# Degrees' transposes at slot 44, fields four per group in the first pass, slots fetched in the second pass

**Profiler page.** The page is one execution under the profiler, slowest core; times in us unless marked ns, Lnnn a source line. Parts: engine busy times, 40 slices in busy tenths (PEclk is TensorE's granted clock), DMA queues, the critical chain, the costliest instruction groups (busy, mean ns, idle before and its releaser), DMA issues. The chain is left out here.

```text
span 8538.8 us, 104857 instructions
## 1 busy us (share of the span) xinstructions
PE 5299.2 (62%) x26204; PEld 4211.2 (49%) x26204; DVE 4858.6 (57%) x12539; ACT 3703.5 (43%) x7706; POOL 4251.9 (50%) x3512
## 2 busy tenths in 40 slices
PE   0892088888988899999799136200900384085077
PEld 0782066666767788888677025200800252053054
DVE  6101367777777677777411765137506794485398
ACT  0352267777777455555322025100500385254234
POOL 1747686665664455555576048740070224402677
PEclk9996599999999999999888568655955686597588
DMA  4673666666665455555465477657865785696586
GB/s 70 196 242 120 195 203 228 211 211 226 213 226 197 173 196 188 193 194 187 155 197 194 156 241 258 201 161 255 319 212 183 274 322 196 218 340 239 190 319 247
DMA packets 709056, 1824.72 MB, mean 214 GB/s; under 512 B 154860, under 2 KB 340466, under 8 KB 708430
## 3 DMA queue, kind: packets, MB, share of 16 engines
q1 hardware_dynamic: 532030, 1556.51, 51.9%
q0 software_dynamic: 126016, 255.86, 10.7%
q10 hardware_dynamic: 50768, 9.83, 0.9%
HBM read 945.66 MB, written 884.01 MB: 214 GB/s over the span
## 5 line engine op out<-in xcount | busy, mean ns | idle before, releaser
L1821 PE MATMUL second_ps_h<-w,second_t 128*128 128x256 f32 x3136 | 714.5, 381 | 13.7 <-ACT second_t L1883 6.7
L1517 POOL DMA_INDIRECT first_got<-sums,first_xw_in x392 | 438.9, 1120 | 435.3 <-PE first_ps_t L1543 312.7
L1821 PEld LDWEIGHTS second_ps_h<-w,second_t 128*128 128x128 f32 x3136 | 583.4, 191 | 89.3 <-issue 8.9
L1796 POOL TENSOR_TENSOR second_x<-second_h3a_out,b_all 128x1024 f32<-128x1024 f32 x98 | 232.2, 2370 | 669.5 <-DVE second_x L1932 607.8
L1105 DVE SCALAR_TENSOR_TENSOR sum_run<-sum_run,not_first_d,sum_rows 128x256 f32<-128x256 f32 x588 | 284.8, 484 | 355.0 <-ACT sum_rows L1066 282.5
L1119 PE MATMUL sum_carry<-sum_run,carry_mat_d 128*128 128x256 f32 x6 | 3.7, 715 | 744.8 <-DVEq L1108 744.8
L1589 PE MATMUL first_ps_h<-wa,first_at 128*128 128x264 f32 x1568 | 396.2, 409 | 103.7 <-DVE first_x_in L1702 96.5
L1578 PE MATMUL first_ps_h<-w,first_zt 128*128 128x256 f32 x1568 | 450.4, 410 | 0.0
L1023 POOL DMA_INDIRECT sum_rows<-h3b,loc x196 | 188.3, 961 | 480.8 <-DVEq L1076 421.4
L1589 PEld LDWEIGHTS first_ps_h<-wa,first_at 128*128 128x128 f32 x1568 | 308.9, 202 | 166.5 <-DVE first_x_in L1702 72.0
L1821 PE MATMUL second_ps_h<-wp,second_tp 128*128 128x256 f32 x1568 | 363.5, 385 | 42.3 <-DVE second_h3a_out L1910 36.8
(11 more groups left out here) (445 smaller groups left out, 16681.5 us busy)
## 6 DMA issues: line engine op xcount, KB each, us to landing
sums<-sum_run SPq DMA_DIRECT2D x112, 896.0 KB, 4.0
x<-first_x_out SPq DMA_DIRECT2D x196, 512.0 KB, 6.8
first_xw_in<-xw SPq DMA_DIRECT2D x98, 528.0 KB, 4.5
h2a<-first_h2a_out SPq DMA_DIRECT2D x98, 528.0 KB, 7.9
h2b<-first_h2b_out SPq DMA_DIRECT2D x98, 528.0 KB, 5.9
project_x<-in_x SPq DMA_DIRECT2D x98, 512.0 KB
xw<-project_rows SPq DMA_DIRECT2D x98, 512.0 KB, 3.1
first_x_in<-in_x SPq DMA_DIRECT2D x98, 512.0 KB, 5.8
```

The source lines that it names most:

```text
L1517: nc.gpsimd.indirect_dma_start(out=got[:, b, j, :], out_offset=None, in_=sums[:, :], in_offset=bass.IndirectOffsetOnAxis(ap=xw_in[:, b, j, ...
L1796: nc.gpsimd.tensor_tensor(x4[:, u, :, :], h3a_out[:, u % 2, :, :], b6_all[:, None, :].broadcast_to([P, GN, D]), ALU.add).then_inc(u6_done, 1)
L1821: last = nc.tensor.matmul(buf[:, j // 2, (j % 2) * D:(j % 2 + 1) * D], v[:, c, j * P:(j + 1) * P], w[:, c, :], start=c == 0, stop=c == 1)
```

**Starting point.**

| what | value |
|---|---|
| median of 3 runs | 8547.48 us (8543.19 to 8551.62) |
| profiled execution: its time, and its span | 8540.62 us, 8538.8 us |
| busy: TensorE, VectorE, ScalarE, GpSimd | 5299.2, 4858.6, 3703.5, 4251.9 us |
| mean transfer rate | 214 GB/s |
| opening: TensorE busy up to 700 us; GpSimd's scatters | 520.17 us into the slice 770 to 780 us |
| first pass: fetches of edge fields, last slice; VectorE's and TensorE's last work | all in the slice 2760 to 2770 us |
| second pass, 2900 to 4000 us: TensorE busy | 96.55 to 97.22% of each 100 us |
| `gat_in`, 5100 to 5400 us: GpSimd, TensorE busy | 86.3 to 86.9%, 67.2 to 70.8% |

**Task.**

```python
edge_index = jnp.stack([src, dst])
x = _layernorm(x + _L0_gnn_ref(x, edge_index, edge_weight, ...), axis=-1)        # GCN, then a two-layer MLP
x = _layernorm(x + _L1_gnn_ref(x, edge_attr_64, src, dst, ...), axis=-1)         # attention, 8 heads, edge features
x = _layernorm(x + _L2_gnn_ref(x, edge_index, ...), axis=-1)                     # two attention layers, 4 heads
x = _layernorm(x + _L3_gnn_ref(x, edge_index, edge_weight, ...), axis=-1)        # two residual GCN blocks, projection
...
deg = jax.ops.segment_sum(ew_sl, row_sl, num_segments=N)
dinv = jnp.where(deg > 0, jax.lax.rsqrt(deg), 0.0)
norm = dinv[row_sl] * ew_sl * dinv[col_sl]
```

**Change tried.** The two transposes of the source degrees move from the projection's slots 50 and 51 to 44 and 45, and ScalarE's square root from slot 54 to 47. In the first pass the fetches of edge fields come four per group from group 49 on (196 in 49 groups) in place of seven per two groups with three batches of seven after the last group. The look-up of slots (`find_slots`) moves from `gat_in`, four per group, to the second pass, two per group after the three bias adds; GpSimd's loop is unrolled there, and is a loop again in `gat_in`.

```diff
@@ place_slots
-            fetch_step, fetch_end = fetch_table(ph, "fields", edge_fields[:, :], t["edge_idx"], fields)
+            landed = [ph.gather_sem(f"fields_landed{b}") for b in range(7)]
...
+            def fetch(pool, n):
+                if n >= 7:
+                    pool.wait_ge(landed[n % 7], 16 * batch * (n // 7))
+                for c in range(n * batch, (n + 1) * batch):
+                    nc.gpsimd.indirect_dma_start(
+                        out=fields[:, c, :], out_offset=None, in_=edge_fields[:, :],
+                        in_offset=bass.IndirectOffsetOnAxis(ap=t["edge_idx"][:, c:c + 1], axis=0)).then_inc(landed[n % 7], 16)
+
             def step(pool, n):
                 if n < half:
                     scatter(pool, n)
-                elif (n - half) % 2 == 0 and (n - half) // 2 < ET // 7:
-                    fetch_step(pool, (n - half) // 4, (n - half) // 2 % 2)
+                else:
+                    fetch(pool, n - half)
 
             def end(pool):
-                for n in range((2 * half - half + 1) // 2, ET // 7):
-                    fetch_step(pool, n // 2, n % 2)
-                fetch_end(pool)
                 for b in range(7):
                     pool.wait_ge(written[b], 16 * ET // 7)
+                    pool.wait_ge(landed[b], 16 * ET // 7)
@@ find_slots
-            batch = 4
+            batch = 2
@@ opening
-                first_turn, root_at = 50, 54
+                first_turn, root_at = 44, 47
@@ second_pass
+                find_step, find_end = find_slots(ph, order[DST])
...
-                    in_slots(pool, NG, [(bias6, 3), (bias7, 8), (bias_p, 9)], U)
+                    def find(k, u):
+                        find_step(pool, group(k, u))
+
+                    straight(NG, [(bias6, 3), (bias7, 8), (bias_p, 9), (find, 0)], U)
+                    find_end(pool)
@@ slot_pass
-                if kind == "gat_in":
-                    find_step, find_end = find_slots(ph, t)
...
-                        straight(SG, [(lambda k, u: find_step(pool, U * k + u), 0), (add_bias, 0)], U)
-                        find_end(pool)
+                        in_slots(pool, SG, [(add_bias, 0)], U)
```

**Forecast.** Three stages bound differently: the opening by GpSimd's scatters waiting for the root, `gat_in` by GpSimd, the second pass by TensorE. 8547.5 - 30 - 60 + 5 gives about 8462 us, range 8432 to 8498.

**After the run.** Faster: a run takes 0.87% less time than it did.

The changed kernel takes 8478.19 us (median of 4 runs, 8461.44 to 8483.36) against 8545.33 us for the kernel before (4 runs): a ratio of 0.9913, with a 95% interval from 0.9901 to 0.9925. The profiled execution took 8474.61 us.

A forecast was written before the change was run, and what follows sets the result against it.

The forecast's parts named there:

- The slots: In `gat_in`, bound by GpSimd: without 192 slot fetches a group falls from 8.2 to about 7 us, saving about 60 us.
- The second pass: Two fetches, about 2.5 us, fit GpSimd's 6.65 us idle per group; TensorE sets the pace; 5 us charged for collisions.
- The feared way to slower: Second pass: both fetches hold VectorE for 0.94 us, 98 groups lose 184 us, kernel about 8640 us; chance of slower 0.03.
- The square root: In the opening, ScalarE's root moves seven projection slots of 4.33 us forward: 30 us less, all on the path.
- The first pass: Four fetches per group instead of seven per two groups still fit GpSimd's slot; the pipeline ends no sooner: 0 us.

**Why the prediction was right in size and wrong in one term.**

The forecast was 8462 us, with 8432 to 8498 as its range, from four terms: 30 us for the earlier square root, 60 us for `gat_in` without its slot fetches, 5 us charged for those fetches in the second pass, and 0 for the first pass. The measured 8478.19 us lies in the range, and the side was right. The range was wide enough to take in a term that was missed: by the traces the first pass cost 22.6 us and `gat_in` gave 4.5 us less than was summed, and the opening and the second pass gave back 8.8 us. The main cause of the result is the look-up of slots leaving `gat_in`: moved alone, it took the kernel from 8543.69 to 8480.36 us, and `gat_in` from 408.4 to 341.4 us.

- The slots. It was said that GpSimd bounds `gat_in`, 192 fetches of 1156 ns and their issue time standing ahead of the bias adds, and that a group would fall from 8.2 us only to about 7 because the loop over store and landing remains. A group takes 6.98 us after, ScalarE still waits 106.7 us for that store, and GpSimd now waits 220.7 us for TensorE. The stage gained 55.5 us in this trace, and 56 to 77 us in those of the five other kernels without the fetches there. Right in mechanism and nearly in size.
- The second pass. It was said that two fetches fit into GpSimd's idle 6.65 us, with 5 us for collisions. First to last sum took 1275.5 us in both traces: no cost at all. The feared way to slower, fetches that hold VectorE in its loop with the last product of a group, did not come: 173 of VectorE's four-element operations began during such a fetch, and they still took 0.16 us.
- The square root. Seven slots of 4.33 us were said to be 30 us, all on the path. In the trace the root moved by 33.6 us and the first pass began 33.8 us sooner; between two kernels that differ in the root alone the medians differ by 23.5 us, the first scatters by 29.3. Right, within what traces of the same code differ by.
- The first pass. The step that failed was: "four per group in place of seven per two groups still fit GpSimd's slot. I count 0." They do fit; GpSimd waits for TensorE before its gathers in most groups. But the sum looked only at GpSimd's load, not at what else its stream does to VectorE. The prediction did name a held VectorE as its danger, but in the second pass and by the fetches; in the first pass it is GpSimd's add that holds. The four fetches shift the bias add of 2.37 us onto VectorE's operations of four elements with two inputs, which then last up to 2.95 us and not 0.16, and the product that waits for VectorE starts later. The pass became 22.6 us longer, up to the start of the next phase. Putting seven per two groups back alone took the changed kernel from 8478.19 to 8456.85 us. That the adds' place is the cause was shown by exchanging the order of adds and fetches, with nothing else changed: 36 groups of the pass fell from 631.4 to 593.9 us, the small operations from 71.7 to 34.9 us, and the kernel to 8383.58 us.

VectorE's extra time does not make the whole loss. Over the 36 groups in the pass's second half, the changed kernel has 9 us more of busy VectorE than the one with seven fetches per two groups put back (462.1 against 453.0 us), and 10 us more of busy TensorE (561.9 against 551.5) for the same matmuls, on the 17 us. One product shows most of it: TensorE idles 6.7 us more in front of it (52.2 against 45.5 us), and it takes 8.4 us more itself (155.8 against 147.4). The second part comes with TensorE's clock. In the changed kernel this product of 16 matmuls took 5.49 us when it came after an idle 2.02 us, behind a multiplication that was held for 2.85 us; the next one, with no idle time in front, took 3.73 us. Timeline of both, and the granted clock (the column after POOL) of the stretches around them:

```profile
2128.96 5.49 PE L1595 MATMUL first_ps_h<-wa,first_at 128*128 128x264 f32 x16 [2.02 <-DVE first_x_in L1708]
...
2146.10 3.73 PE L1595 MATMUL first_ps_h<-wa,first_at 128*128 128x264 f32 x16
```

```profile
2129.00:2134.00 5.00, 5.00 (x15) 3.99 (x16) 4.67 (x15) 1.17 (x3) 3.78 (x5) 0.66 0.43 95
...
2146.00:2150.00 4.00, 4.00 (x23) 3.43 (x22) 3.83 (x14) 3.16 (x8) 2.88 (x3) 1.00 0.28 57
```

A share of 0.66 means that this stretch was run partly at the lower of the two levels, 1.2 GHz in place of 2.4. Here the wait for a held VectorE cost twice, once as idle time and once in the product behind it. Neither part was tried alone.

**What to carry to other kernels.**

When work is moved within an engine's program, ask not only whether the engine has room but what its next instruction will then run beside. In these traces GpSimd's add of 2.37 us held VectorE's operations with two inputs in SBUF (the engines' working memory) until it ended, an operation of 0.16 us for up to 2.95 us. It did not hold the statistics (0.41 to 0.43 us beside the add) or the reciprocals (0.18 us at most): set such an add beside these, and put the indirect DMAs beside the small two-input operations, which took 0.16 us there unless an add came right behind the DMA. Here the order of two steps shortened the pass by 81 us, more than the whole change brought.

**What the runs showed of the hardware that was not expected.**

VectorE also holds GpSimd. An indirect DMA issued alone took 0.94 us; the one at 2104.27 us, which began 0.13 us into VectorE's two-input sum of 1.23 us, took 1.91 us. In the 36 groups of that kernel, 61 indirect DMAs began during such a sum, with a median of 1.62 us. GpSimd had time for it here.

Every sixth group of the first pass takes longer, in every kernel: with adds before fetches the intervals between adds run, in one turn of the loop, 15.6, 15.3, 15.4, 15.4, 15.6 and then 21.8 us; in the kernel before, the intervals between VectorE's third sums run 14.9 to 16.9 us and then 23.0. The loops of the pass are unrolled by six, so the longer one comes once per turn of the loop; whether the jump causes it was not tried.

`gat_in` is not a fixed length. From its first bias add to the next phase's first gather it took 331.4 to 352.9 us in the six kernels that have the same code there, so a single trace settles such a stage only to some 20 us.
